# Perceiver block: splitting the writes of the softmax shift, and copying the sums behind the first key piece

**Profile.** How to read it: one execution, slowest core, us unless ns; L and a number is a source line. 1 busy time by engine, 2 the same in 40 slices (tenths; PEclk the granted TensorE clock), 3 DMA queues, 4 the chain that set the end, 5 groups by cost and what they waited for, 6 DMA issues and landing times.

```text
span 2988.0 us, 75727 instructions
## 1 busy us (share of the span) xinstructions
PE 2581.4 (86%) x32180; PEld 2159.7 (72%) x32180; DVE 1544.9 (52%) x2565; ACT 1403.5 (47%) x2563; POOL 896.7 (30%) x868
## 2 busy tenths in 40 slices
PE   6999823237999999999999999999999973799997
PEld 3555511137888888888888888888888742799997
DVE  3434377733545446445455455454554523577775
ACT  1212111114565565565656656656656431455564
POOL 1000023443333433443442443343433203211121
PEclk9999955569999999999999999999999965899999
DMA  8888600031010010110110101101101002566664
GB/s 332 327 312 327 240 0 0 0 111 45 24 38 32 24 46 23 35 35 23 35 35 24 46 24 32 37 24 35 35 24 35 2 2 105 171 199 218 202 209 149
DMA packets 48582, 270.21 MB, mean 90 GB/s; under 512 B 4896, under 2 KB 23584, under 8 KB 33696
## 3 DMA queue, kind: packets, MB, share of 16 engines
q1 hardware_dynamic: 40160, 255.82, 23.6%
q0 software_dynamic: 8160, 10.29, 2.2%
HBM read 247.58 MB, written 20.61 MB: 90 GB/s over the span
## 4 chain that ended last, share of the span: by engine, by line
issue 39%; PE 28%; POOL 20%; DVE 6%; DMA 3%; ACT 2%; POOLq 1%; SPq 0%; DVEq 0%; ACTq 0%
POOL k_lo L539 7%; POOL ctx_lo L547 6%; PE PS L1035 3%; PE PS L1015 3%; PE PS L1380 2%; PE PS L1381 2%; PE PS L1382 2%; POOL qbd_lo L552 2%; PE PS L1302 1%; PE PS L1397 1%; PE PS L1399 1%; PE PS L1398 1%; POOL sideB L566 1%; DMA unit_raw<-in_experts 1%; PE PS L1163 1%
## 5 line engine op out<-in xcount | busy, mean ns | idle before, releaser
L1649 DVE TENSOR_REDUCE mpart<-PS 128x1 f32<-128x802 f32 (+1 forms) x512 | 485.2, 986 | 436.9 <-PE PS L1151 435.9
L835 ACT ACTIVATE probs<-PS 128x1024 f32<-128x1024 f32 (+1 forms) x416 | 425.3, 1023 | 218.5 <-PE PS L1302 213.9
L539 POOL TENSOR_TENSOR k_lo<-sideB,k_hi 128x400 fp32r<-128x400 f32 (+1 forms) x256 | 248.8, 972 | 352.8 <-ACT k_hi L771 352.4
L547 POOL TENSOR_TENSOR ctx_lo<-ctx_raw,ctx_hi 128x801 fp32r<-128x801 f32 x128 | 224.6, 1763 | 427.9 <-ACT ctx_hi L783 427.9
L1302 PE MATMUL PS<-qbd_hi,k_hi 64*128 64x256 f32 (+1 forms) x1664 | 312.8, 371 | 0.0
L1151 PE MATMUL PS<-k_hi,qbd_hi 128*128 128x512 f32 (+2 forms) x1024 | 266.5, 362 | 28.5 <-POOL ctx_lo L547 13.7
L1163 PE MATMUL PS<-probs,vals 128*32 128x64 f32 x13312 | 272.9, 222 | 4.3 <-ACT probs L835 3.2
L1163 PEld LDWEIGHTS PS<-probs,vals 128*32 128x32 f32 x13312 | 205.2, 109 | 67.3 <-ACT probs L835 15.2
L770 ACT COPY sideB<-PS 128x400 f32<-128x400 f32 (+1 forms) x256 | 126.4, 494 | 242.3 <-PE PS L1131 212.9
L1138 PE MATMUL PS<-wkv_hi,ctx_hi 128*128 128x256 f32 (+1 forms) x832 | 236.4, 284 | 0.0
L1302 PE MATMUL PS<-qbd_hi,k_lo 64*128 64x256 f32 (+1 forms) x1664 | 235.0, 278 | 0.0
(11 more groups left out here) (325 smaller groups left out, 6120.2 us busy)
## 6 DMA issues: line engine op xcount, KB each, us to landing
unit_raw<-in_experts SPq DMA_DIRECT2D x46, 1536.0 KB, 7.1
ctxN<-in_ctxN SPq DMA_DIRECT2D x16, 3328.0 KB, 10.9
ctxT<-in_ctxT SPq DMA_DIRECT2D x16, 3204.0 KB, 10.4
ctx_raw<-in_ctxT SPq DMA_DIRECT2D x64, 801.0 KB, 4.4
slots_d<-pad_rows SPq DMA_DIRECT2D x2, 2990.0 KB, 18.6
xg<-slots_d SPq DMA_DIRECT2D x23, 260.0 KB, 2.7
x<-in_x SPq DMA_DIRECT2D x1, 2048.0 KB, 9.8
sum_d<-x SPq DMA_DIRECT2D x1, 2048.0 KB, 6.3
```

The costliest lines, as they stand in the source:

```text
L539: g.tensor_tensor(k_lo[:, n, a, c:c + width], k_raw[p % 2][:, 0:width], k_hi[:, n, a, c:c + width].bitcast(F32), ALU.subtract).then_inc(s. ...
L547: g.tensor_tensor(ctx_lo[:, a, cols], ctx_raw[:, cols], ctx_hi[:, a, cols].bitcast(F32), ALU.subtract).then_inc(s.ctx_lo_ready, 1)
L835: act.activation(probs[rows, t % PROBS, :], PS[rows, 1024 * (t % 2):1024 * (t % 2) + 1024], ACT.Exp).then_inc(s.pr_ready, 1)
L1649: v.tensor_reduce(mpart[:, pair, half:half + 1], PS[:, at:at + width], AX, ALU.max).then_inc(s.mx_red, 1)
```

**Starting point.**

| what | before |
|---|---|
| median of three executions | 2992.09 us (2989.82 to 2993.52) |
| the profiled execution | 2989.82 us, span 2988.0 us |
| TensorE matmul busy | 2581.4 us (86%) |
| VectorE busy | 1544.9 us (52%) |
| ScalarE busy | 1403.5 us (47%) |
| GpSimd busy | 896.7 us (30%) |
| VectorE reductions of the maxima, x512 | 485.2 us, 986 ns each |
| ScalarE exponentials, x416 | 425.3 us, 1023 ns each |
| TensorE busy from 720 to 2430 us, the stage of the change | 1677.43 of 1710 us |
| there, waits of L1151 (TensorE, PE and PEld) for VectorE's reductions | 11.2 us and 40.4 us |

**Reference program.**

```python
def _L1_xattn_ref(x, mem, W_kv, W_q, W_proj, b_proj):
    kv = (mem @ W_kv).reshape(B, Nkv, 2, HEADS, HEAD_DIM)
    k = kv[:, :, 0].transpose(0, 2, 1, 3)
    v = kv[:, :, 1].transpose(0, 2, 1, 3)
    q = (x @ W_q).reshape(B, Nq, HEADS, HEAD_DIM).transpose(0, 2, 1, 3)
    attn = jnp.einsum('bhqd,bhkd->bhqk', q, k) * SCALE
    attn = jax.nn.softmax(attn, axis=-1)
    out = jnp.einsum('bhqk,bhkd->bhqd', attn, v)
    out = out.transpose(0, 2, 1, 3).reshape(B, Nq, C)
    return out @ W_proj + b_proj
...
x = x + _L1_xattn_ref(_layernorm(x, axis=-1), ctx_1024, L1_xattn_W_kv, L1_xattn_W_q, L1_xattn_W_proj, L1_xattn_b_proj)
```

**Change tried.** Two things move. ScalarE copies the sums of the batch before after it has copied out the first key piece, and no longer ahead of it. VectorE writes each part of the shift with one instruction for each of the two column halves (8 partitions x 256) where one instruction wrote both (8 partitions x 512); the semaphore rises after the second of the two, so TensorE still counts four. The values written are the same.

```diff
@@ ScalarE
                     if not (last and b == 1):
                         pieces_evac[0] = 0
-                        if not (first and b == 0):
-                            copy_sums()
-                        for piece in PIECES:
+                        for k, piece in enumerate(PIECES):
                             evac(piece, (b + 1) % 2)
+                            if k == 0 and not (first and b == 0):
+                                copy_sums()
                         T["k_lo"].up(len(K_PIECES))
@@ VectorE
                 for r in range(2):
                     for part in range(2):
                         rows = slice(64 * r + 32 * part, 64 * r + 32 * part + PAIRS)
-                        own_pair = ident[rows, rows.start:rows.start + PAIRS].rearrange("p (a s h) -> p a s h", a=KT, s=2)[:, :, r, :]
-                        v.tensor_tensor(shift[rows, :].rearrange("p (a h q) -> p a h q", a=KT, h=2),
-                                        sh8[rows, part, None, None, :].broadcast_to([PAIRS, KT, 2, P]),
-                                        own_pair[:, :, :, None].broadcast_to([PAIRS, KT, 2, P]), ALU.mult).then_inc(s.shift_ready, 1)
+                        for a in range(KT):
+                            mine = slice(rows.start + 4 * a + 2 * r, rows.start + 4 * a + 2 * r + 2)
+                            ins = v.tensor_tensor(shift[rows, a * 256:a * 256 + 256].rearrange("p (h q) -> p h q", h=2),
+                                                  sh8[rows, part, None, :].broadcast_to([PAIRS, 2, P]),
+                                                  ident[rows, mine, None].broadcast_to([PAIRS, 2, P]), ALU.mult)
+                        ins.then_inc(s.shift_ready, 1)
```

**Outcome.** The edit cost 0.53% of the run time.

The changed kernel takes 3006.79 us (median of five, 3005.45 to 3011.18) against 2991.39 us before (median of five): a ratio of 1.0053, 95% interval 1.0039 to 1.0068, so 15.4 us slower. TensorE's busy time is the same as before, 2581.7 against 2581.4 us. The profiled execution has a span of 3010.8 us, so the traces differ by 22.8 us, some of it outside the changed stage. Inside the stage, from the first matmul of the maxima (L1151) to the last, the time grew from 1701.2 to 1718.6 us, by 17.4 us.

A forecast was written before the change was run, and what follows sets the result against it. TensorE was taken to set the end of the second attention over the context, busy 1677 of 1710 us. Shift 22 plus sums 5 made 27 us, less about 2 absorbed: +25 us, 3017 us, range 3002 to 3031.

The forecast's parts named there:

- the 2 us absorbed: Second attention over the context: about 2 us of the 27 us summed for both edits is taken up by later waits.
- There is no slack under the shift: TensorE's matmuls begin at once when the 2.83 us block of shift writes ends, so a longer block delays the scores.
- the 16.4 us: TensorE's total wait for the shift before the change, read as about one wait a batch.
- Eight writes take 0.6 to 0.8 us more than four: VectorE's shift block: fixed part of some 180 ns paid four times more, 3.4 to 3.6 us a batch, say 22 us.
- The strongest way to the other side: Paired shift writes overlap at no extra cost, late copy wholly absorbed: 2991 us; chances faster 0.05, within 0.2% 0.09.
- The late copy of the sums stalls TensorE by about 0.6 us a batch, and later waits absorb most of it: Sums copied behind the first key piece: 0 to 0.3 us a batch remains, some 5 us; VectorE is not delayed.
- The 1.6 us a batch: TensorE's wait for the reductions of the maxima, a little after the sums, expected to absorb most of the stall.
- Nothing is gained by the new place: ScalarE's old copy of the sums was over 0.9 us ahead of the key piece and never held it up.

**Why the prediction held in its direction and range, and where it was off.**

The main cause of the 15.4 us: each edit lengthens a wait of TensorE, which is the engine that sets the end of this stage, once in each batch. The block of writes to the shift, for which TensorE waits with nothing else to do, became 0.27 us longer; the wait for the sums is new, and some 0.3 us of it stay after a later, shorter wait. The two parts cost about the same. With only the shift written in eight pieces the kernel took 8.8 us more (ratio 1.0026, interval 1.0016 to 1.0037), with only the sums copied later 9.5 us more (1.0034, 1.0021 to 1.0048). Their sum, 18.3 us, lies within what the interval of the whole change allows (11.7 to 20.3 us).

- **The kernel gets slower, 3017 us in a range of 3002 to 3031.** It took 3006.79 us. The direction was right, and so was the path of both parts: a longer block with nothing to hide it, and a stall for the sums. The forecast growth of 25 us was too large. That total also hid two misses of opposite sign: 22 us was put on the shift, which cost 8.8, and 5 us on the sums, which cost 9.5. That they offset each other is luck: with the shift at its 8.8 us and the sums at the forecast 5 us, less the 2 us absorbed, the sum would have been 3003 us, just inside the range.
- **There is no slack under the shift.** Right. The block of writes grew from 2.83 to 3.10 us, 0.27 us x 32 = 8.6 us, and the split alone cost 8.8 us. With the eight writes ordered so that each changes rows, the block took 3.55 us, 0.72 us x 32 = 23 us, and the kernel took 25.4 us more (interval 19.4 to 27.8). TensorE starts on the shift 0.05 to 0.06 us after the block ends in each case. But the 16.4 us that the prediction read as TensorE's wait for the shift do not show this: 12.8 us of them are waits of the weight loads, which run ahead, and the matmuls waited once, for 3.6 us. What shows it is the timeline: in the batch looked at, the last matmul ahead ended at 1201.82 us and the shift's began at 1201.85, before the change. So a longer block costs in full. Whether a shorter one would gain anything was not tested.
- **Eight writes take 0.6 to 0.8 us more than four.** This step failed; it is the term that was mis-sized, 0.27 us measured. The duration of one write was nearly right (414 ns, against 434 ns taken from an f32 write of 256 columns on all 128 rows), but durations were added up, and these writes overlap in part. The second write of a pair goes to the same eight rows and starts 0.35 us after the first, so the pair takes 0.75 us. A write to other rows starts 0.43 us or more after the one before it, behind its end. With the same eight writes ordered so that each one changes rows, the steps were 0.44 to 0.45 us and the block 3.55 us, inside the 3.4 to 3.6 us of the prediction. The single writes of before all changed rows, and started 0.71 us apart at 683 ns each: they never overlapped, so the split cost less than its extra fixed parts.
  The Trainium skill says on the page "VectorE: DVE Perf Modes", section "Two Vector instructions with no wait between them", as a model: an instruction whose start quadrant (a group of 32 partitions) differs, for an input from that of the last read or for the output from that of the last write, starts only when every earlier one has finished. The four groups of eight rows start at 0, 32, 64 and 96, and this case's steps of 0.35 us within a group and 0.43 to 0.45 us across groups agree with it. Here inputs and output change rows together, so no run tells them apart.
- **The strongest way to the other side: pairs overlap because no semaphore stands between their writes, and the split costs nothing.** The overlap came, its reason was wrong, and it was not large enough. With a semaphore raised by each of the eight writes, the steps were still 0.35 and 0.43 us and the time 2999.78 us, against 2999.80 us with one for each pair. The Trainium skill, page "VectorE: DVE Perf Modes", section "The DRAIN you can't avoid", reports of eight copies that a semaphore after each costs nothing over one after the last; the traces agree, with these two times. A pair takes 0.75 us, a single write of both halves 0.683, plus in both cases 0.03 us to the next block: 0.07 us more, four times a batch.
- **The late copy of the sums stalls TensorE by about 0.6 us a batch, and later waits absorb most of it.** The stall was about right: 0.53 us without a matmul in the batch looked at, and 16.3 us in 31 waits over the stage. (The prediction's own figures, 1179.1 less 1178.37, give 0.73 and not 0.6; the copy overlapped the key piece ahead of it by 0.12 us.) VectorE was indeed not delayed. The absorption was too generous. In the queue of weight loads the waits for the sums rose by 25.8 us and those for the reductions fell by 16.3 us, in the run with the copy moved alone, so 9.5 us stayed, 0.3 us a batch, at the upper end of the 0 to 0.3 us that had been counted. The 1.6 us a batch were no measure of the room. They add two queues that wait for the same reductions, 11.2 us of the matmuls and 40.4 us of the weight loads, and the last batch alone has 14 of the weight loads' 75 waits. In every batch between the first and the last there were two waits of the weight loads, of 0.53 and 0.49 us, and only the first of them was given back. In TensorE's steps the matmuls on the sums came 0.69 us later and the wait that vanished was worth 0.36 us, so about 0.33 us a batch stayed.
- **Nothing is gained by the new place.** Right. With the copy late but the denominators spread after the second key piece, so that TensorE did not stall, the kernel took 2992.83 us, ratio 1.0006 (0.9997 to 1.0015): no loss and no gain. So the cost of the move was TensorE's stall, and the time shows nothing else. A version with the early copy and the denominators moved was not run; what speaks against a hidden cost on ScalarE is that the waits alone, 9.5 us, account for the 9.2 us by which the stage grew with the copy moved alone.

**What to carry to other kernels.**

When a block of short instructions stands right ahead of the bottleneck, measure the steps between their starts and not only their durations: neighbours may overlap, and here the order of the same eight writes was worth 15 us. Keep writes to the same rows next to each other. A copy that the bottleneck is about to wait for belongs ahead of work that is needed later, or the waiting engine should be given a piece of its own work first, as one key piece of 1.1 us did here (1178.00 to 1179.10 us, start to start).

**What the runs showed of the hardware that was not expected.**

- Two VectorE writes of 8x256 to the same eight rows started 0.35 us apart though each takes 0.41 us; to other rows 0.43 to 0.45 us apart. A semaphore on each write changed neither. The writes of 8x512, each to other rows than the one before, started 0.71 us apart and took 0.68 us each.
- A copy of 128x256 from PSUM on ScalarE took 372 to 373 ns when it ran alone and 390 ns directly behind the copy of a key piece, which it overlapped: it started at 1235.73 with the other running from 1235.35 for 0.50 us.
